# New load order, Pool's additions of the first experts' results, and unrolled stages in a four-layer graph and expert kernel

## The edit

SyncE loads x first and splits one counter of loads in two; Pool issues the experts' weights after its first and second sends; the Laplacian and the split of the first experts' biases (`prepare`) come behind the statistics and scalings of the first pair. The rows for empty places are written before the sends are waited for. Pool, not DVE, adds the first experts' results, tile by tile as they land, and the second graph layer waits for its own tiles; its loop is written out, with an order of its own for the last pair. Beta and the second experts' output bias are added inside the loop of groups (a DMA copies XT to total_T beforehand). The last norm goes by tile, transposes total_T directly, and writes into XT. Three barriers are left of seven.

```diff
+END_C = [(name, i) for name, i in ORDER_C if name in BEHIND_C]
+
+
+def walk_out(order, ahead, behind, end, item, begun=lambda: None):
...
+        LOADS, LAYER_LOADS = 9, 6
         SENDS = 16 * 2 * 2 * BLOCKS
 
         @block.sync
         def _(sp):
             L = s["loaded"]
+            sp.dma_start(X[:, 0:PB, :], xd[:, 0:PB, :]).then_inc(s["x_first"], 16)
             sp.dma_start(C[:], consts).then_inc(s["table_in"], 16)
+            sp.wait_ge(s["cleared_adj"], 1)
+            sp.dma_start(adjB[0:NODES, 0:NODES], adj).then_inc(s["adj_in"], 16)
+            sp.dma_start(adjB[NODES:P, NODES:P], adj).then_inc(s["adj_in"], 16)
+            for i, w in enumerate(a0[k] for k in ("w1_loop", "w1_neigh", "w2_loop", "w2_neigh")):
+                sp.dma_start(gw[:, i, :], w).then_inc(s["layer_in"], 16)
+            for i, b in enumerate((a0["b1"], a1["b1"])):
+                sp.dma_start(gb[:, i:i + 1], b.rearrange("(p a) -> p a", a=1)).then_inc(s["layer_in"], 16)
             sp.dma_start(bias_scrap[0][:, 0:EXPERTS * D], b0["b2"].rearrange("(a e) d -> a (e d)", a=1)
                          .broadcast_to([3, EXPERTS * D])).then_inc(s["bias_in"], 16)
             sp.dma_start(bias_scrap[0][:, EXPERTS * D:N_BIAS], a0["b2"].rearrange("(a d) -> a d", a=1)
                          .broadcast_to([3, D])).then_inc(s["bias_in"], 16)
...
+            for t in range(1, PAIRS):
+                sp.dma_start(X[:, t * PB:(t + 1) * PB, :],
+                             xd[:, t * PB:(t + 1) * PB, :]).then_inc(s["x_in"], 16)
             sp.dma_start(gate_w[:, 0, :], b0["gate_w"]).then_inc(L, 16)
-            sp.dma_start(gate_w[:, 1, :], b1["Wr"]).then_inc(L, 16)
             at = 0
             for v in (a1["b2"], b1["gamma"], b1["beta"], b0["gate_b"], b1["br"]):
                 n = v.shape[0]
                 sp.dma_start(wide[:, at:at + n],
                              v.rearrange("(a n) -> a n", a=1).broadcast_to([P, n])).then_inc(L, 16)
                 at += n
-            for t in range(1, PAIRS):
-                sp.dma_start(X[:, t * PB:(t + 1) * PB, :],
-                             xd[:, t * PB:(t + 1) * PB, :]).then_inc(s["x_in"], 16)
+            sp.dma_start(gate_w[:, 1, :], b1["Wr"]).then_inc(L, 16)
+            for i in range(2):
+                sp.dma_start(gw[:, 4 + i, :], a1[("W1", "W2")[i]]).then_inc(L, 16)
             sp.dma_start(b1b[:], b1["b2"]).then_inc(s["late_in"], 16)
 
             sp.wait_ge(s["empty_set"], 2)
@@ -447,15 +422,15 @@
                                  const("idle")[:, j * BLOCKS:(j + 1) * BLOCKS].unsqueeze(2)).then_inc(s["idle_in"], 16)
             sp.wait_ge(s["idle_in"], 2 * 16 * IDLE0)
 
+            sp.wait_ge(s["rows_set"], 1)
+
+            def rows_at(at):
+                return placed[bass.ds(at, SLOTS0), :].rearrange("(p k) c -> p k c", k=BLOCKS)
+
+            for at in numbers(ET.SP, empty_from, 0, EXPERTS, EMPTY - SLOTS0):
+                sp.dma_start(rows_at(at), empty_rows).then_inc(s["emptied"], 16)
             for i in range(ROW_BUFS):
                 sp.wait_ge(s[f"send{i}"], SENDS * ((PAIRS - i + ROW_BUFS - 1) // ROW_BUFS))
-            sp.wait_ge(s["rows_set"], 1)
-
-            def rows_at(at):
-                return placed[bass.ds(at, SLOTS0), :].rearrange("(p k) c -> p k c", k=BLOCKS)
-
-            for at in numbers(ET.SP, empty_from, 0, EXPERTS, EMPTY - SLOTS0):
-                sp.dma_start(rows_at(at), empty_rows).then_inc(s["emptied"], 16)
             sp.wait_ge(s["emptied"], 16 * EXPERTS)
             for g in range(GROUPS0):
                 if g >= X_SLOTS:
@@ -471,15 +446,16 @@
                     sp.wait_ge(s["x2"], t - Y_TILES + 1)
                 sp.dma_start(y_tiles[t % Y_TILES], by_tile[t]).then_inc(s[f"y_in{t % Y_TILES}"], 16)
 
+            for j in range(TILES):
+                sp.wait_ge(s["c_cxT"], j + 1)
+                if j >= TILES - 2 * Y_TILES:
+                    sp.wait_ge(s["x2"], TILES - Y_TILES + (j - (TILES - 2 * Y_TILES)) // 2 + 1)
+                sp.dma_start(total_T[:, j * TILE:(j + 1) * TILE], of_XT(j * TILE, TILE)).then_inc(s["started"], 16)
+
+            for j in range(TILES):
+                sp.wait_ge(s["e_done"], j + 1)
+                sp.dma_start(od[:, j * BLOCKS:(j + 1) * BLOCKS, :], result(j)).then_inc(s["stored"], 16)
+            sp.wait_ge(s["stored"], 16 * TILES)
...
-            load_experts(W0[:, :, 0:HIDDEN], by_chunk(W0), b0a, b0, s["weights"])
-            load_experts(W1[:, :, 0:HIDDEN], by_chunk(W1), b1a, b1, s["weights1"])
...
                     send(p)
+                    if p == 0:
+                        pool.wait_ge(s["halved"], 1)
+                        load_experts(W0[:, :, 0:HIDDEN], by_chunk(W0), b0a, b0, s["weights"])
+                    if p == 1:
+                        load_experts(W1[:, :, 0:HIDDEN], by_chunk(W1), b1a, b1, s["weights1"])
 
             walk_out(ORDER_A, AHEAD_A, BEHIND_A, END_A, item)
 
@@ -600,22 +578,22 @@
                                             work[6 + g % Y_SLOTS][:, j * P:(j + 1) * P], None) \
                         .then_inc(s[f"y_out{g % Y_SLOTS}"], 16)
 
-            pool.wait_ge(s["phase"], 3 * 5)
-            beta = wide[:, 2 * D:3 * D]
-            with pool.Fori(0, TILES) as t:
-                for k in range(BLOCKS):
-                    last = nc.gpsimd.tensor_tensor(X[:, bass.ds(t * BLOCKS + k, 1), :],
-                                                   X[:, bass.ds(t * BLOCKS + k, 1), :],
-                                                   beta.rearrange("p (a d) -> p a d", a=1), ALU.add)
-                last.then_inc(s["beta1"], 1)
-
-            pool.wait_ge(s["phase"], 3 * 6)
+            for j in range(TILES):
+                pool.wait_ge(s[f"y_in{j % Y_TILES}"], 16 * (j // Y_TILES + 1))
+                xs = X[:, j * BLOCKS:(j + 1) * BLOCKS, :]
+                nc.gpsimd.tensor_tensor(xs, tile3(y_tiles[j % Y_TILES][:, 0, :]), xs, ALU.add) \
+                    .then_inc(s["x2_first"], 1)
+                pool.wait_ge(s["x2_first"], j + 1)
+                nc.gpsimd.tensor_tensor(xs, tile3(y_tiles[j % Y_TILES][:, 1, :]), xs, ALU.add).then_inc(s["x2"], 1)
+
+            pool.wait_ge(s["graphs_set"], 1)
+            beta = wide[:, 2 * D:3 * D].unsqueeze(1).broadcast_to([P, BLOCKS, D])
 
             def gather(it):
                 for i in range(RING):
                     n = it * RING + i
                     graphs = numbers(ET.Pool, slot_graph, n * GROUP, GROUP, GRAPHS + GROUP - 1)
-                    if type(n) is not int:
+                    if type(n) is not int or n >= RING:
                         pool.wait_ge(s["up1"], n - RING + 1)
                     for g, graph in enumerate(graphs):
                         last = nc.gpsimd.tensor_copy(group_x(i)[:, g * NODES:(g + 1) * NODES],
@@ -623,18 +601,18 @@
                     last.then_inc(s["x_group"], 1)
 
             gather(0)
-            with pool.Fori(1, GROUPS // RING) as it:
+            with pool.Fori(1, TILES + 1) as it:
                 gather(it)
+                xs = X[:, bass.ds(it * BLOCKS - BLOCKS, BLOCKS), :]
+                nc.gpsimd.tensor_tensor(xs, xs, beta, ALU.add).then_inc(s["beta1"], 1)
+            for it in range(TILES + 1, GROUPS // RING):
+                gather(it)
 
             pool.wait_ge(s["beta1"], TILES)
+            for j in range(TILES):
+                pool.wait_ge(s["e_gamma"], j + 1)
+                nc.gpsimd.tensor_tensor(result(j), result(j), X[:, j * BLOCKS:(j + 1) * BLOCKS, :], ALU.add) \
+                    .then_inc(s["e_done"], 1)
...
+            for j in range(TILES):
+                if j >= 4:
+                    pe.wait_ge(s["e_norm"], j - 3)
+                transposes(bank[4 + j % 4], total_T[:, j * TILE:(j + 1) * TILE]).then_inc(s["e_T"], 1)
...
+            ready(ACT.Sqrt)
+            end_phase(act, 3)
+
+
+            def std_e(j):
+                act.wait_ge(s["e_stat"], j + 1)
+                nc.scalar.activation(sdE[:, j % 2], mvE[:, j % 2, :, 1], ACT.Sqrt, bias=eps).then_inc(s["e_std"], 1)
+
+            def norm_e(j):
+                act.wait_ge(s["e_inv"], j + 1)
+                for b in range(BLOCKS):
+                    last = nc.scalar.activation(result(j)[:, b, :], bank[4 + j % 4][:, b * P:(b + 1) * P],
+                                                ACT.Identity, scale=invE[:, j % 2, 0, b:b + 1],
+                                                bias=invE[:, j % 2, 1, b:b + 1])
+                last.then_inc(s["e_norm"], 1)
+
+            for j in range(TILES):
+                std_e(j)
+                if j:
+                    norm_e(j - 1)
+            norm_e(TILES - 1)
...
+            def prepare():
+
+                link(V_.reduce_sum(vs[:, 0:1], adjB[:], AX_X))
+                link(V_.reduce_sum(vs[:, 1:2], adjT[:], AX_X))
...
+                V_.tensor_copy(beforeb[:], const("before"))
+                dve.wait_ge(s["empty_set"], 1)
```

(178 more changed lines are left out.)

220 lines of the change are left out of this document (80 added, 140 removed).

## The program it belongs to

```python
x = x + gnn0(layernorm(x), adj)        # two graph convolutions with relu, (x + h) * 0.5
x = x + ffn0(layernorm(x))             # each token to the best 2 of 8 experts
x = x + gnn1(layernorm(x), adj)        # needs the eigenvectors U of the Laplacian of adj
x = x + ffn1(layernorm(x))             # routed by graph: best 2 of 8 experts, layer norm with gamma, beta

def gnn1(f, A):
    deg = A.sum(0) + A.sum(1) - diagonal(A)
    _, U = eigh(D**-0.5 @ (diag(deg) - A) @ D**-0.5)
    return U @ (relu((U.T @ f) @ W1 + b1) @ W2 + b2)

def ffn1(x):                           # x: 128 graphs, 64 nodes, 128 features
    w = top2_weights(softmax(mean(x, nodes) @ Wr + br))
    y = sum_e w[e] * (gelu(x @ W1[e] + b1[e]) @ W2[e] + b2[e])
    return layernorm(y + x) * gamma + beta
```

## Where the time went without the edit

| what | us |
|---|---|
| median of 3 runs (1013.64 to 1026.07) | 1023.13 |
| the profiled execution's own time | 1027.81 |
| its span in the trace | 1026.0 |
| busy: PE, DVE, ACT, POOL | 701.0, 719.7, 501.0, 464.3 |
| chain that ended last: PE, DVE, ACT, issue, DMA | 40%, 36%, 8%, 6%, 3% |

### Profiler output for the unedited kernel

How to read it: one execution, slowest core, us unless ns; L and a number is a source line. 1 busy time by engine, 2 the same in 40 slices (tenths; PEclk the granted TensorE clock), 3 DMA queues, 4 the chain that set the end, 5 groups by cost and what they waited for, 6 DMA issues and landing times.

```text
span 1026.0 us, 15869 instructions
## 1 busy us (share of the span) xinstructions
PE 701.0 (68%) x3286; PEld 498.4 (49%) x3286; DVE 719.7 (70%) x3330; ACT 501.0 (49%) x1210; POOL 464.3 (45%) x852
## 2 busy tenths in 40 slices
PE   0388787788787425988898782048781279999831
PEld 0265665665665323655555552035541167777621
DVE  2777867776867671878777786768876766666695
ACT  0265655655654313433443340049982056677674
POOL 4003756856766760776666664000006433343144
PEclk9978768777778556989998895569995589999955
DMA  9800100100110115333333313510000000000023
GB/s 260 218 1 1 47 27 21 47 30 21 43 35 21 38 50 175 97 106 102 96 90 96 93 59 112 186 61 0 0 1 0 0 1 0 0 0 0 1 70 94
DMA packets 45483, 59.06 MB, mean 58 GB/s; under 512 B 11166, under 2 KB 28713, under 8 KB 45292
## 3 DMA queue, kind: packets, MB, share of 16 engines
q1 hardware_dynamic: 35084, 34.48, 11.8%
q0 software_dynamic: 10336, 23.89, 7.0%
HBM read 30.05 MB, written 28.29 MB: 57 GB/s over the span
## 4 chain that ended last, share of the span: by engine, by line
PE 40%; DVE 36%; ACT 8%; issue 6%; DMA 3%; SPq 2%; POOL 2%; DVEq 2%; ACTq 0%; POOLq 0%; PEldq 0%
PE bank L653 37%; DVE rec L1418 6%; DVE piv L1416 5%; ACT work L1070 2%; DVE work L1454 2%; ACT work L1143 2%; DMA total_T<-results 2%; POOL placed L581 1%; PE bank L657 1%; PE bank L662 1%; DVE hs_ L1321 1%; DVE stA L1603 1%; DVE pairs L1698 1%; DVE X L1463 1%; DVE H L1328 1%
## 5 line engine op out<-in xcount | busy, mean ns | idle before, releaser
L653 PE MATMUL bank<-work,ring 128*128 128x256 f32 (+1 forms) x732 | 225.4, 455 | 10.5 <-DVE work L1753 5.5
L599 POOL DMA_INDIRECT results<-work,result_rows x156 | 151.0, 968 | 99.2 <-DVE work L1454 62.1
L653 PEld LDWEIGHTS bank<-work,ring 128*128 128x128 f32 x732 | 136.2, 198 | 69.1 <-issue 34.5
L581 POOL DMA_INDIRECT placed<-XT,place_rows x128 | 128.5, 1004 | 37.9 <-issue 37.9
L942 ACT ACTIVATE work<-bank 128x512 f32<-128x512 f32 x119 | 69.8, 595 | 101.7 <-PE bank L662 88.3
L621 POOL COPY work<-XT 128x64 f32 x288 | 55.3, 236 | 99.5 <-PE bank L653 84.6
L607 POOL TENSOR_TENSOR X<-X,wide 128x128 f32 x64 | 26.4, 451 | 148.2 <-DVEq L646 148.2
L1753 DVE TENSOR_TENSOR work<-work,slot_gate 128x512 f32<-128x512 f32 x72 | 49.8, 692 | 52.2 <-ACT work L1106 52.1
L657 PE MATMUL bank<-C,work 128*128 128x128 f32 x192 | 39.0, 350 | 67.8 <-ACT work L970 27.4
L1106 ACT ACTIVATE work<-bank,b1a 128x256 f32<-128x256 f32 x144 | 60.3, 470 | 46.9 <-PE bank L653 46.9
L653 PE MATMUL bank<-ring,work 128*128 128x128 f32 x624 | 81.2, 284 | 0.2 <-ACT work L1047 0.2
(11 more groups left out here) (373 smaller groups left out, 1528.8 us busy)
## 6 DMA issues: line engine op xcount, KB each, us to landing
XT<-placed SPq DMA_DIRECT2D x39, 288.0 KB, 3.1
total_T<-results SPq DMA_DIRECT2D x16, 512.0 KB, 5.1
placed<-total_T SPq DMA_DIRECT2D x15, 288.0 KB, 3.2
X<-x SPq DMA_DIRECT2D x8, 512.0 KB, 7.3
out<-work SPq DMA_DIRECT2D x16, 256.0 KB, 2.3
results<-work,result_rows POOLq DMA_INDIRECT x156
placed<-XT,place_rows POOLq DMA_INDIRECT x128, 2.3
C<-constants SPq DMA_DIRECT2D x1, 1075.0 KB, 5.5
```

What stands on the lines that cost most here:

```text
L581: pool.indirect_dma_start(placed, bass.IndirectOffsetOnAxis(at, 0), rows2[p % ROW_BUFS][:, b, :], None) \
L599: pool.indirect_dma_start(results, bass.IndirectOffsetOnAxis(at, 0), work[6 + g % Y_SLOTS][:, j * P:(j + 1) * P], None) \
L653: return nc.tensor.matmul(o, l, r, start=start, stop=stop)
```

## On the chip

The kernel now needs 3.8% less time.

The changed kernel takes 981.84 us (median of 4 runs, 980.43 to 984.29) against 1021.94 us before: ratio 0.962, 95% interval 0.9556 to 0.9684. The profiled executions are slower ones of their kernels, 1027.81 us before and 984.29 after, so the traces stand 43.5 us apart and the medians 40.1.

The account below looks back on a forecast made before the run. Five places were taken to lie on the chain that set the end, engines meeting at barriers; savings of 58 us off 1023, with 5 allowed back, gave 970 us, 950 to 992 eight times in ten.

Parts of the forecast that it names:

- the two moves into the group loop: Beta's additions moved out of the routing, minus 9 us, and the second experts' output bias moved into the loop, minus 8.
- in the loop, which PE holds, 16 small operations mostly hide: Group loop: 16 small bias operations replace four large ones of 11 us before the first group and mostly hide; minus 8.
- 5 us for beta and the weight loads together: Allowance against the gains: 5 us for weight loads on Pool inside the first layer and for beta beside DVE.
- Routing: DVE's 128x256 comparison took 9951 ns while Pool added beta; moving those additions into the group loop saves 9 us.
- Bias before the loop: Before the first group, four 128x2048 operations of the output bias at four times 690 ns each, 11 us.
- Adding the first experts' results: Before the graph layer, DVE's 32 additions run alone for 22 us; Pool starts earlier but slows DVE's small operations; minus 14.
- the starvation named as the rival: Pool's 45 us of additions starve DVE, the eigenvector stage waits until Pool ends; about 1028 us, slower given 0.02.
- Start: Chain to the first reduction step: x first and no weight loads at the start bring it from 43.2 near 28; minus 15.
- The loss that I feared from weight loads on Pool inside the first layer: First layer: weight loads on Pool cost time, within a 5 us allowance shared with beta beside DVE.
- Empty rows before the sends are waited for: Writing the rows for empty places before the sends are waited for saves 5 us.
- Last norm: Last norm: work by tile, without ACT's copies, with DVE still the limit; minus 5 us.
- The dropped barriers: Barriers behind the stages, where the engines met: dropping them saves 2 us.

## Looking back

### Why the prediction was right in sum and wrong about the group loop

The time before was 1021.94 us; the forecast was 970 us with a range of 950 to 992, and 981.84 us was measured. The direction and the range held. The gain was 40 us instead of 53, because the two moves into the group loop, forecast to save, cost more than they saved: 30.3 us in the loop against 20.1 in front of it (14.5 in the routing, 5.6 at the bias). That the range held is partly luck: the loop's loss of 28.5 us was met by stages that gained more than forecast, in the traces 8.8 us in the routing, 3.4 at the first experts' results, 3.6 in the last norm and 3.3 at the empty rows.

**The main cause of the measured outcome.** The change took work off the chain in front of the group loop, 62 us of it, and put part of it into the loop, where it cost 28.5 us (140.1 us from first to last `scale` before, 168.6 after). With the output bias left out of the loop the kernel took 966.32 us, and with beta left out as well 951.49 us and the loop 137.5. So the 16 bias operations cost 15.5 us and Pool's 16 additions of beta 14.8 us of the kernel's time. A turn of four groups took 7.78 us before, 9.73 after, 8.68 without the bias and 7.78 again without both.

**The failed step: that in the loop, which PE holds, 16 small operations mostly hide.** PE was busy 19.8 of 20 us in the loop before, and DVE only 12 to 13. But PE needs `scale` of each group in time, and gelu, `scale` and `down` are a chain. One addition of beta, 1.27 us on Pool, starts just ahead of a `scale` and stretches it from 0.69 to 1.60 us; the kernel lost as much as that (14.8 us over 16 turns is 0.92), so nothing was hidden. One bias costs DVE 0.69 us, 0.27 of waiting for the addition before it, and 1.00 of standing still behind it, together 1.96, and half of that was hidden (15.5 us over 16 turns is 0.97). PE idled 32.0 us for `scale` where it had idled 5.5. I gave 5 us for beta and the weight loads together, and 3 of the 11 for the bias. What fills the 1.00 us, the trace shows: the program waits for the bias, then turns the loop and reads four graph numbers into registers (one load of 0.35 us), while the gelu that `scale` needs is already done; without beta and bias that load starts before the last addition ends. A kernel with this wait elsewhere was not tried.

The trace before had shown how little room there was. In its loop PE's weight loads had waited for `scale` 52 times (who waited for whom, 828.5 to 969 us: us in total, times, longest us):

```profile
PEld bank L653 <- DVE work L1753: 21.1, 52, 5.1
```

```profile
880.00:900.00 20.00, 19.79 (x83) 14.79 (x83) 12.79 (x55) 13.85 (x31) 8.00 (x42) 1.00 0.00 0
```

The second line is a stretch of the windows view of that loop: length, busy us of PE, PE's weight loads, DVE, ACT and Pool with their instructions, the clock, DMA's share and GB/s.

**Routing: predicted minus 9 us for beta's move, measured minus 17.8 from the first reduction to slot_graph.** The comparison that took 9951 ns was right, and small operations beside Pool had also doubled (three of 128x8 took 451 to 519 ns where they take 231 now). The term was too small by itself, and yet the move won nothing: with beta put back in the routing the kernel took 982.14 us, the routing 14.5 us more and the loop 14.7 less. The other 3.3 us of the 17.8 stay open.

**Bias before the loop: predicted minus 11 for it.** The four operations took 2280 ns each, 9.1 us. The way from slot_graph, the table of the groups' graphs, to the first `scale` shrank by only 5.6 us, from 9.7 to 4.1: in those 4.1 us the first group's copies, `up` and gelu run, and before the change they had run beside the bias (its last operation ended 3.1 us behind that gelu). I had taken the bias as standing alone. Against the 15.5 us in the loop this part of the change lost 9.9 us, where I had forecast a gain of 8.

**Adding the first experts' results: predicted minus 14, measured minus 17.** The graph layer's first scaling gained 25.2 us on adjB, and the eigenvector stage gave back 7.8, since Pool's additions stretched DVE's operations of 64x64 up to 1.3 us. With the additions back on DVE the kernel took 1000.45 us, 18.6 more; 3.5 of it came in the group loop, where it is not explained, so the move itself is worth some 15 us. With Pool held until the stage had ended, it took 976.77 us: the stage was back at 20.6 us from 30.1, and the kernel 5.1 us faster. So the starvation named as the rival is there, but no operation of the stage took longer than 1.34 us, about one Pool instruction (1.27 us); DVE gets its turn between two of them, and the stage, over at 634.1 us, did not wait for the last addition, which ended at 656.4.

**Start: predicted minus 15, measured minus 10.6 at the first reduction step and 4.0 more in the first layer.** I put the whole gain at the first step, on x first and the weights gone from the start together; that it came to 14.6 us in all, 4.0 of it in the layer, is luck. With the weight loads alone put back to the start the kernel took 993.76 us and the first step began at 40.2 us instead of 43.1 before the change and 32.5 after: 11.9 of the 14.6 us are the weights' 4 MB out of x's way, and the new order without that brought about 3. The term for the first step was too large by 4.4 us, and the adjacency's landing at 8.4 us, ACT's table load of 1.3 us and the second pair's statistics of 1.6 us stand before the step; how they share the 4.4 was not tried. The first layer itself took 325.2 us with late weights and 329.2 with early ones, as before the change. PE's granted clock was 0.75 or 0.76 in two of its eight parts of 41 us before the change and in three with the weights put back, and not under 0.77 with late ones, but for the last part, where it was under 0.6 in all three; whether the clock made the difference stays open. The loss that I feared from weight loads on Pool inside the first layer did not come.

**Empty rows before the sends are waited for: predicted minus 5; from the last reduction step to the first gelu the traces show minus 8.3.** The eight writes went out 15 us before the first load of rows, where it had been 8. This was not undone by itself.

**Last norm: predicted minus 5, minus 8.6 in the traces, from its first statistics to the end; not tried by itself.** ACT's copies, 9.3 us, are gone, and DVE's small operation beside Pool takes 466 ns on average instead of 882, for half as many columns and twice as often.

**What did nothing.** The second graph layer took 98.8 us between its first and last scaling before and after: its loop written out and its new last pair moved no time. The dropped barriers, predicted minus 2, show in no stage by themselves and were not tried.

On the shared port: the Trainium skill, page SBUF — State Buffer, section "Who interferes with whom", says that a DVE instruction with two SBUF inputs contends with a GpSimd instruction that reads SBUF, and that the one that starts first holds the ports for its whole length. The traces agree for most: `scale` with two SBUF inputs 1.60 us beside beta, additions from PSUM 0.21 us throughout, statistics with one input 275 ns beside Pool as without. One input did not keep every operation free: one that scales 64x64 by a number per row took 1.34 us beside Pool and 0.25 before. And for one the traces differ: the 128x256 comparison in the routing waited through 23 and 27 of Pool's instructions of about 0.46 us, 9951 ns before and 11600 ns with beta put back there; the measurement decides.

### What to carry to other kernels

An engine with 35% idle time in a loop can still be the one that PE waits for: before work is moved into a loop, read how long before the waiting engine needs it the releasing operation ends (here there was no room: 0.91 us more in one `scale` of each turn cost the kernel 0.92 a turn), not how busy its engine is. A wait at the end of a loop's turn lays the turn itself and its register loads bare: 1.00 us each time here. Work moved to Pool is good where it shortens a wait that stood alone, and bad beside a chain of small DVE operations; holding Pool back until the chain has ended was worth 5 us more here. At a start, look at what else is loading beside the first chain's loads before crediting an order of the work.

### What the runs showed of the hardware

- DVE operations of 64x64 with SBUF inputs, beside Pool's additions of 1.27 us, took up to 1.34 us where they take 0.22 to 0.25 alone; one operation of 128x256, 0.43 us alone, took 9.95 and 11.6 us, until 0.3 us behind the end of Pool's run of additions.
- The hold goes both ways: Pool's copies of 128x64 in the loop took 278 ns on average with beta and the bias in it, 262 without the bias and 237 without both.
- With the 4 MB of weights asked for at the start, one issue of a 512 KB load held SyncE for up to 7 us; PE, idle meanwhile, stood at a granted clock of 0.50 (1.2 GHz) from 30 to 38 us, where it worked at 1.00 with the weights later.
